# Edge messages weighted in full by VectorE, so that the segment sum has 130 columns in place of 258

### Which function is being tuned?

```python
for _ in range(3): g = lightgcn(g, src, dst)           # mean of the senders' rows
x = layernorm(x + g)
fs, fr = flux_mlp(x[src]), flux_mlp(x[dst])            # 128 columns: 64 x 2 directions
flux_send = einsum('ecd,ed->ec', fs.reshape(n_e, 64, 2), nvec)
flux_recv = einsum('ecd,ed->ec', fr.reshape(n_e, 64, 2), nvec)
a = a_mlp((x[src] + x[dst]) * 0.5)                     # 64 columns
flux = 0.5 * (flux_send + flux_recv) - 0.5 * a * (x[src] - x[dst])
out = layernorm(x + x + segment_sum(flux, dst))
```

### Which lines change?

The node table gets `alw x` and `alb x` in place of x (alw, alb: weight and shift of the a-layer norm) and two columns of ones side by side, 322 columns; x itself is stored apart (X1). Per step, VectorE multiplies both flux directions by the normals in one operation, adds them, subtracts `alb x`, and after the a-layers forms `alw x * w` and subtracts it. The sum takes columns w, message and normals: 130. `done` and `finish` put the node's own terms in with fewer operations. In `later_layers` the ring of rows goes from 6 to 4, ScalarE's copy of x goes, and VectorE makes the two products.

```diff
-W5 = 4 * C + 2
+W5, SC = 5 * C + 2, 2 * C + 2
-RN = 6
-X_Y, X_X, X_F0, X_F1 = 0, C, 2 * C, 3 * C + 1
+RN = 4
+X_Y, X_F0, X_N, X_F1, X_W, X_B = 0, C, 2 * C, 2 * C + 2, 3 * C + 2, 4 * C + 2
+S_W, S_U, S_N = 0, C, 2 * C
...
@@ later_layers, VectorE
+                for to, by in ((X_W, alw_b), (X_B, alb_b)):
+                    oi.link(dve.tensor_tensor(row[:, slot, :, to:to + C], xn[:, slot, :, :], by[:, :].unsqueeze(1).broadcast_to([P, 2, C]), ALU.mult))
...
@@ edge_pass, TensorE
-                        mm = pe.matmul(raw_ps[h.b % 2][q * NW:(q + 1) * NW, :], sel[:, h.b, t, :], rows[:, h.b, t, :],
+                        mm = pe.matmul(raw_ps[h.b % 2][q * NW:(q + 1) * NW, :], sel[:, h.b, t, :], rows[:, h.b, t, 0:SC],
...
@@ edge_pass, VectorE, flux
-                for d, at in ((0, X_F0), (1, X_F1)):
-                    own_f = rows[:, h.b, :, at:at + C + 1]
-                    dve.tensor_tensor(own_f, own_f, et[:, h.b, 2 + d, :].unsqueeze(2).broadcast_to([P, TL, C + 1]), ALU.mult)\
-                        .then_inc(sems["order_v"], 1)
-                dve.wait_ge(sems["order_v"], 2 * h.c + 2)
-                to = rows[:, h.b, :, X_F0:X_F0 + C]
-                dve.tensor_tensor(to, to, rows[:, h.b, :, X_F1:X_F1 + C], ALU.add).then_inc(sems["v_made"], 1)
+                both = rows[:, h.b, :, X_F0:X_F1 + C].rearrange("p t (d c) -> p t d c", d=2)
+                dve.tensor_tensor(both, both, et[:, h.b, 2:4, :].rearrange("p d t -> p t d").unsqueeze(3).broadcast_to([P, TL, 2, C + 1]), ALU.mult)\
+                    .then_inc(sems["order_v"], 1)
+                dve.wait_ge(sems["order_v"], 2 * h.c + 1)
+                to = rows[:, h.b, :, X_F0:X_F0 + C]
+                dve.tensor_tensor(to, to, rows[:, h.b, :, X_F1:X_F1 + C], ALU.add).then_inc(sems["order_v"], 1)
+                dve.wait_ge(sems["order_v"], 2 * h.c + 2)
+                dve.tensor_tensor(to, to, rows[:, h.b, :, X_B:X_B + C], ALU.subtract).then_inc(sems["v_made"], 1)
...
@@ edge_pass, VectorE, scale
+                own_x = rows[:, h.b, :, X_W:X_W + C]
+                dve.tensor_tensor(own_x, own_x, w, ALU.mult).then_inc(sems["weighed"], 1)
+                dve.wait_ge(sems["weighed"], h.c + 1)
                 dve.wait_ge(sems["v_made"], h.c + 1)
-                dve.tensor_tensor(rows[:, h.b, :, X_F1:X_F1 + C], w, rows[:, h.b, :, X_X:X_X + C], ALU.mult).then_inc(sems["scaled"], 1)
+                to = rows[:, h.b, :, X_F0:X_F0 + C]
+                dve.tensor_tensor(to, to, own_x, ALU.subtract).then_inc(sems["scaled"], 1)
```

More of the change, by code:

```diff
@@ L194, in build_program @@
     BASE_F = scratch("bases_f", (RR * ER // SUB,))
-    ACC = scratch("node_sums", (NP, W5))
+    ACC = scratch("node_sums", (NP, SC))
     top = ExitStack()
@@ L231, in build_program @@
                 nc.all_engine_barrier()
[L232 to L235, removed]
+                later_layers(nc, A, XP2, XP3, x_parts, rcnt, src_at, near_at, values, x, T5, X1, Y3, eps_col, ident,
+                             fWh, fbh, fWo, fbo, flw, flb, aWh, alw, alb)
+            edge_pass(nc, T5, X1, Y3, ET, NEAR16, BASE, BASE_F, ACC, ident, eps_col, aWh, abh, aWo, abo, cnt, alw, alb, out)
+            finish(nc, ACC, T5, X1, out, cnt, alw, alb)
             nc.all_engine_barrier()
@@ L1110, in from_item, with later_layers @@
     return not isinstance(it.n, int) or it.n >= n
-def later_layers(nc, A, XP2, XP3, parts, rcnt, src_at, near_at, values, x, T5, Y3, eps_col, ident,
-                 fWh, fbh, fWo, fbo, flw, flb, aWh):
+def later_layers(nc, A, XP2, XP3, parts, rcnt, src_at, near_at, values, x, T5, X1, Y3, eps_col, ident,
+                 fWh, fbh, fWo, fbo, flw, flb, aWh, alw, alb):
     with semaphores(nc) as sem_, ExitStack() as ctx:
@@ L1134, in later_layers @@
         flw_b, flb_b = sb("flw", [P, 2 * C]), sb("flb", [P, 2 * C])
+        alw_b = sb("alw", [P, C])
+        alb_b = sb("alb", [P, C])
         acc = [ctx.enter_context(nc.psum_tensor(f"two_acc{i}", [P, 512], F32)) for i in range(2)]
@@ L1146, in later_layers @@
         cleared, loaded, setup = sem("cleared"), sem("loaded"), sem("setup")
-        names = "squares rooted normed turned x_ready h_ready m_ready y_ready y_done o_ready o_used sq_ready var2 std_ready row_done y3_done x_copied"
+        names = "squares rooted normed turned x_ready h_ready m_ready y_ready y_done o_ready o_used sq_ready var2 std_ready row_done y3_done"
         sems = {k: sem(k) for k in names.split()}
         row_stored = [sem(f"row_stored{b}") for b in range(RN)]
-        n_loaded = 16 * (2 * 8 + 3 + 2)
+        n_loaded = 16 * (2 * 8 + 5 + 2)
         block = ctx.enter_context(nc.Block())
@@ L1168, in _ @@
                 act.dma_start(wo[r, :], fWo).then_inc(loaded, 16)
-            for t, a in ((bo, fbo), (flw_b, flw), (flb_b, flb)):
+            for t, a in ((bo, fbo), (flw_b, flw), (flb_b, flb), (alw_b, alw), (alb_b, alb)):
                 act.dma_start(t[:, :], a.partition_broadcast(P)).then_inc(loaded, 16)
@@ L1195, in node @@
                 act.activation(xT[:, :], tp, ACT.Copy).then_inc(sems["x_ready"], 1)
-                if from_item(it, RN):
-                    act.wait_ge(row_stored[it.slot], 32 * it.turn)
-                act.activation(row[:, it.slot, :, X_X:X_X + C], xn[:, it.slot, :, :], ACT.Copy).then_inc(sems["x_copied"], 1)
                 for i in range(3):
@@ L1220, in store @@
                 sp.wait_ge(sems["y3_done"], it.n + 1)
-                sp.wait_ge(sems["x_copied"], it.n + 1)
                 sp.wait_ge(sems["row_done"], it.n + 1)
@@ L1226, in store @@
                 sp.dma_start(T5.rearrange("(j p) c -> p j c", p=P)[:, bass.ds(it.at, 2), :], row[:, it.slot, :, :])\
+                    .then_inc(row_stored[it.slot], 16)
+                sp.dma_start(X1.rearrange("(j p) c -> p j c", p=P)[:, bass.ds(it.at, 2), :], xn[:, it.slot, :, :])\
                     .then_inc(row_stored[it.slot], 16)
@@ L1240, in _ @@
             for b in range(RN):
-                sp.wait_ge(row_stored[b], 32 * len(range(b, PAIRS, RN)))
+                sp.wait_ge(row_stored[b], 48 * len(range(b, PAIRS, RN)))
         @block.tensor
@@ L1337, in _ @@
             oi = Chain(dve, item_order)
-            for at in (X_F0 + C, X_F1 + C):
-                oi.link(dve.memset(row[:, :, :, at:at + 1], 1.0))
+            oi.link(dve.memset(row[:, :, :, X_N:X_N + 2], 1.0))
             oi.link(dve.memset(ones[:, :], 1.0))
@@ L1358, in _ @@
                     step(Chunk(r, 2 * PARTS + 1 + p, 2 * PARTS))
-            LINKS, FIRST_LINKS = 24, 10
+            LINKS, FIRST_LINKS = 26, 10
             def flux(m, slot, turn, b2, full):
@@ L1365, in flux @@
                 if full:
-                    dve.wait_ge(row_stored[slot], 32 * turn)
+                    dve.wait_ge(row_stored[slot], 48 * turn)
                 dve.wait_ge(sems["y_ready"], m + 1)
@@ L1400, in norm @@
                 if from_item(it, RN):
-                    dve.wait_ge(sems["x_copied"], it.n - RN + 1)
+                    dve.wait_ge(row_stored[it.slot], 48 * it.turn)
                 oi.link(dve.tensor_reduce(xw[:, :, :], sums, AX, ALU.add))
@@ L1619, in layer_norm, with edge_pass @@
     o.link(dve.tensor_tensor(h, h, wide(stat), ALU.mult))
-def edge_pass(nc, T5, Y3, ET, NEAR16, BASE, BASE_F, ACC, ident, eps_col, aWh, abh, aWo, abo, cnt, alw, alb, out):
+def edge_pass(nc, T5, X1, Y3, ET, NEAR16, BASE, BASE_F, ACC, ident, eps_col, aWh, abh, aWo, abo, cnt, alw, alb, out):
     LAG = 4
@@ L1640, in edge_pass @@
         ssq = sb("ssq", [P, 2, TL])
-        raw_rows, seg = sb("raw_rows", [P, 4, W5]), sb("seg", [2 * NW, RB, W5])
+        raw_rows, seg = sb("raw_rows", [P, 4, SC]), sb("seg", [2 * NW, RB, SC])
         base_i = sb("base_i", [1, SUBS + 2], I32)
@@ L1660, in edge_pass @@
         bh = sb("bh", [P, 3])
-        node_sums, own = sb("node_sums", [P, 2, W5]), sb("own", [P, 2, W5])
+        node_sums, own = sb("node_sums", [P, 2, SC]), sb("own", [P, 2, W5])
+        x_own = sb("x_own", [P, 2, C])
         res, mix, done_sq = sb("res", [P, 2, C]), sb("mix", [P, 2, C]), sb("done_sq", [P, 2, C])
@@ L1666, in edge_pass @@
         mp = [ps(f"mp{i}", [P, 4 * P]) for i in range(2)]
-        raw_ps = [ps(f"raw{b}", [P, 512])[:, 0:W5] for b in range(2)]
-        fold_ps = ps("fold_ps", [P, 512])[0:2 * NW, 0:W5]
+        raw_ps = [ps(f"raw{b}", [P, 512])[:, 0:SC] for b in range(2)]
+        fold_ps = ps("fold_ps", [P, 512])[0:2 * NW, 0:SC]
         names = ("cleared loaded setup order_a order_b ramps issued y_made tp_made sel_made h0_made h1_made h2_made m1_made m2_made "
-                 "zp_made zp_used sq_made ssq_made std_made order_v v_made scaled raw_made raw_out edge_set fold_made seg_out stored padded storing base_in "
+                 "zp_made zp_used sq_made ssq_made std_made order_v v_made weighed scaled raw_made raw_out edge_set fold_made seg_out stored padded storing base_in "
                  "done_in done_used done_squares done_rooted done_made done_out order_c")
```

(54 more changed lines are left out.)

### What did one profiled run look like?

The page is one execution under the profiler, slowest core; times in us unless marked ns, Lnnn a source line. Parts: engine busy times, 40 slices in busy tenths (PEclk is TensorE's granted clock), DMA queues, the critical chain, the costliest instruction groups (busy, mean ns, idle before and its releaser), DMA issues. The chain is left out here.

```text
span 7771.7 us, 157885 instructions
## 1 busy us (share of the span) xinstructions
PE 5977.4 (77%) x50020; PEld 4561.0 (59%) x50222; DVE 4121.5 (53%) x8134; ACT 2669.7 (34%) x5093; POOL 5783.5 (74%) x5108
## 2 busy tenths in 40 slices
PE   2799999899999999566667666766666667666665
PEld 2699999899999999334334333444344334343433
DVE  7899989522224444444545545544554455445544
ACT  0698889400001111233333333333333333333332
POOL 5788888577766665677777777777777777777774
PEclk7899999999999999677788887888787887788887
DMA  5343433566656565444444444444444444444443
GB/s 139 135 146 129 147 129 146 180 227 219 219 207 208 197 223 183 107 118 126 128 131 130 127 127 127 129 131 128 127 128 126 127 129 129 127 128 127 128 127 85
DMA packets 573042, 1132.76 MB, mean 146 GB/s; under 512 B 302681, under 2 KB 381829, under 8 KB 555267
## 3 DMA queue, kind: packets, MB, share of 16 engines
q0 software_dynamic: 214272, 513.07, 25.6%
q1 hardware_dynamic: 342966, 583.43, 21.5%
q10 hardware_dynamic: 15197, 28.99, 1.3%
HBM read 920.47 MB, written 204.50 MB: 145 GB/s over the span
## 5 line engine op out<-in xcount | busy, mean ns | idle before, releaser
L1769 POOL DMA_INDIRECT edge_rows<-node_table,edge_et x3224 | 3558.6, 1104 | 984.5 <-issue 947.3
L1786 PE MATMUL edge_tp<-ident,edge_yc 128*128 128x128 f32 x1612 | 593.6, 380 | 1414.2 <-ACT edge_h L1864 1378.4
L815 POOL DMA_INDIRECT two_rows<-x_parts,src_at x1120 | 1089.6, 973 | 573.1 <-issue 355.4
L1290 PE MATMUL two_acc<-x_parts,two_win 128*128 128x192 bf16 x16072 | 1398.0, 248 | 43.3 <-issue 26.2
L1290 PEld LDWEIGHTS two_acc<-x_parts,two_win 128*128 128x128 fp8e4 x16072 | 1353.0, 99 | 57.2 <-issue 45.4
L1978 DVE TENSOR_REDUCE edge_ssq<-edge_sq 128x8 f32<-128x512 f32 x403 | 276.4, 686 | 2032.1 <-ACT edge_sq L1871 2032.1
L1858 ACT ACTIVATE edge_yc<-edge_rows 128x512 f32<-128x512 f32 x403 | 253.6, 630 | 3124.5 <-DMA edge_rows<-node_table,edge_et 3090.6
L1797 PE MATMUL edge_mp<-edge_h,edge_W 128*128 128x512 f32 x1612 | 1268.8, 933 | 1.7 <-ACT edge_h L1864 1.7
L1786 PEld LDWEIGHTS edge_tp<-ident,edge_yc 128*128 128x128 f32 x1612 | 307.8, 191 | 1590.2 <-issue 1382.4
L1048 ACT ACTIVATE one_win<-one_count 128x784 fp8e4<-128x784 f32 x1312 | 1070.7, 825 | 132.3 <-PE one_count L999 67.1
L815 POOL DMA_INDIRECT one_rows<-x_parts,src_at x560 | 875.1, 1563 | 170.6 <-issue 170.6
(11 more groups left out here) (324 smaller groups left out, 6924.9 us busy)
## 6 DMA issues: line engine op xcount, KB each, us to landing
two_win<-adjacency SPq DMA_DIRECT2D x82, 3136.0 KB
adjacency<-one_win SPq DMA_DIRECT2D x41, 3136.0 KB
edge_near<-near_ids SPq DMA_DIRECT2D x403, 192.0 KB
edge_rows<-node_table,edge_et POOLq DMA_INDIRECT x3224
node_sums<-edge_seg SPq DMA_DIRECT2D x806, 32.2 KB
two_rows<-x_parts,src_at POOLq DMA_INDIRECT x1120
edge_yd<-y_parts SPq DMA_DIRECT2D x806, 12.0 KB
node_table<-two_row SPq DMA_DIRECT2D x49, 258.0 KB, 11.6
```

What stands on the lines that cost most here:

```text
L815: pool.indirect_dma_start(rows[:, b % 2, e, :], None, XP.rearrange("p (j c) -> (p j) c", c=3 * C), bass.IndirectOffsetOnAxis(ap=src_at[:, ...
L1290: mm = pe.matmul(acc[b][:, half * 3 * C:(half + 1) * 3 * C], win[:, b, half, j, :].bitcast(FP8), now[:, j, :], start=(j == 0), stop=(j == ...
L1769: pool.indirect_dma_start(rows[:, h.b, t, :], None, T5, bass.IndirectOffsetOnAxis(ap=et[:, h.b, 0, t:t + 1].bitcast(I32), axis=0))\
L1786: pe.matmul(to, yc[:, h.b % 2, 2 * pr:2 * pr + 2, :].rearrange("p t c -> p (t c)"), ident[:, :], is_transpose=True, start=True, stop=False)
```

### What were the times without the change?

| | before |
|---|---|
| median of 3 runs | 7775.54 us (7768.09 to 7782.59) |
| profiled execution, its time and span | 7774.1 us, 7771.7 us |
| busy: PE, PEld, DVE, ACT, POOL | 77%, 59%, 53%, 34%, 74% |
| 400 to 1100 us: busy PE, DVE, POOL; granted clock | 685.91, 644.55, 585.79 us; 1.00 |
| 1100 to 2700 us | 1527.14, 679.14, 1114.49 us; 0.98 |
| 4500 to 5500 us (edge stage) | 699.04, 503.39, 783.06 us; 0.80 |
| 7500 to 7772 us (its end and the finish) | 161.98, 122.43, 149.14 us; 0.78 |

### Faster or slower?

The edit cost 0.8% of the run time.

The changed kernel takes 7840.5 us, median of 8 runs (7834.45 to 7846.22), against 7779.81 us for the kernel before in its 8 runs: ratio 1.008, 95% interval 1.0069 to 1.0091, so 0.8% slower. The profiled execution spans 7836.5 us at a mean granted clock of 0.857.

The account below looks back on a forecast made before the run. The prediction took GpSimd's back-to-back row gathers, 11.24 us a step, as the bound. Gather delays of 0.38 us less 0.07, over 403 steps, gave +125 us, of which half was taken; the finish sheds 2 to 3 us: 7,835 us, range 7,670 to 7,990.

Parts of the forecast that it names:

- GpSimd's gathers bound the edge stage, and the savings of TensorE and ScalarE are hidden: Edge stage: eight back-to-back gathers make a step 11.24 us, so work taken from TensorE and ScalarE comes off waiting engines.
- A longer row is hidden: Edge gathers: rows of 322 columns against 258 raise traffic by a quarter, with DMA engines half idle.
- VectorE operations between SBUF tiles hold up gathers: Edge stage: such operations delay the gather beginning under them; without this, the time stays near 7,770 us.
- Starts that fall at random over the 1.25 us from one gather to the next: Edge gathers: an operation of length w costs about w x w / 2.5, 0.19 us for each added 0.69 us.
- The other added operation, the last subtract of the scaling: Scaling in the edge stage: one of two added 0.69 us VectorE operations, claimed to cost 0.19 us a step.
- the strongest way to a faster kernel: Edge stage: products move past the sixth gather's start, its 0.68 us delay falls to about 0.3: 7,622 us; faster 0.25.
- The sum gave +125 us: Edge stage: 0.38 us for two added operations less 0.07 for merged products, +0.31 us x 403 steps; half taken.
- The finish would shed 2 to 3 us: Finish: eight short operations fewer, 2 to 3 us saved.

Follow-up runs that it names:

- run 162: Not a run label: 162 counts bf16 comparisons. "That run" is the changed kernel with one input of all five flux and scaling operations from PSUM: 7310.42 us.

### Why was the prediction right, and where its sum was luck?

The kernel got 60.7 us slower (7779.81 to 7840.5 us), and the main cause is one added VectorE operation of 0.69 us per step, the subtract of `alb x` from the flux. It runs when one of GpSimd's row gathers begins, both its inputs are in SBUF, and the gather waits for its end: 0.20 us for 402 gathers in 403 steps, 80.8 us. With one input of that subtract read from PSUM (a tile of zeros, so the term is left out), at the same place and length, the kernel took 7767.3 us, 73 less. The rest of the change gives back some 12 us by that run, some 20 by 80.8 less 60.7.

- **GpSimd's gathers bound the edge stage, and the savings of TensorE and ScalarE are hidden: right.** TensorE's busy time fell by 295 us and ScalarE's by 96 us over the span; GpSimd's busy and issue time still filled 1003 us of a 1000 us window (789.4 + 213.6, cut at its edges).

- **A longer row is hidden: right, and it even helped.** With the node-table rows of the kernel before widened from 258 to 322 columns and nothing else changed in the edge stage, the kernel took 7739.95 us, ratio 0.995 (0.9934 to 0.9967). The shortest and the median gather stayed 942 and 946 ns.

- **VectorE operations between SBUF tiles hold up gathers: right.** With one input of all five operations of the flux and the scaling moved to PSUM, as many operations at the same lengths, the kernel took 7310.42 us (one run) and the mean gather fell from 1125 to 962 ns. A delayed gather ends 0.816 us after the end of the operation that held it, and an undelayed one takes 0.946 us, so it waits about 0.13 us after its start. The Trainium skill, page SBUF — State Buffer, section Who interferes with whom, states that a VectorE instruction with two SBUF inputs contends with a GpSimd instruction that reads SBUF; these runs agree (576 us of delays with, 51 without). The same section infers that a `tensor_tensor` leaves the issuing of GpSimd's DMAs alone; for these indirect gathers the runs show the opposite, 80.8 us behind one subtract. That the gather's read of its row numbers is what waits is not shown apart.

- **Starts that fall at random over the 1.25 us from one gather to the next, so that each of the two added operations costs 0.19 us a step: wrong step, and the sum came out by luck.** The starts are locked to the operations. The flux products (1.23 us) catch 402 gathers in 403 steps; a gather so caught ends 0.82 us after their end, the next one begins 0.30 us later and waits 0.13 us after that, 1.25 us behind the products' end. The add runs from 0.03 to 0.73 us behind that end, the subtract from 0.76 to 1.45. So the add never delays this gather, and the subtract does nearly every time, by 1.45 - 1.25 = 0.20 us. In nearly all steps of the run the gather behind the products starts 1.121 to 1.130 us after their end. That the formula also gave 0.19 is chance.

- **The other added operation, the last subtract of the scaling, was given 0.19 us too: wrong, its hold cost nothing net.** Gathers waited 77.0 us for it, but with one of its inputs in PSUM the kernel took 7856.72 us, and was no faster for it (the changed kernel took 7840.5): the flux products' delays rose by 85 us. A gather let go before the products only comes under them sooner and is freed at the same moment. What the operation does by moving the products 0.7 us later is not shown apart.

- **The added 0.7 us would move the flux products past the sixth of a step's eight gathers and save 153 us, the strongest way to a faster kernel: half right.** The products did move past the sixth gather, whose delays fell from 311 to 105 us over the run; but the seventh's rose from 191 to 378 and the eighth's from 1 to 86. The products' own delays fell by 72 us, from 459.8 to 387.9, and the two subtracts added more than that.

- **The sum gave +125 us, and half of it was taken because the mechanism was unsure: right in number for another reason.** The mechanism was there in full, and the hold of one of the two operations cost nothing net.

- **The finish would shed 2 to 3 us: near.** From its first VectorE operation on nodes to the end of the span it is 22.7 us before and 19.5 after, 3.2 less. From the start of the last gather to that operation it is 59.4 us before and 56.1 after, another 3.3 that the prediction had not counted.

What stays open is how the 13 us by which the gathers grew less than the subtract's 80.8 (67.7 measured) divide between the longer row, the merged products and the later flux; the widening alone gave 36 us less, and the parts move each other's phases.

### What carries over to other kernels?

Where GpSimd's indirect gathers bound a stage, count VectorE's operations with two inputs in SBUF that run while gathers are issued: an operation off the critical path by its own engine can still be on it through the gather that it holds. Look at the trace for which operation's end the long gathers follow; delays of neighbouring gathers replace each other, so what counts is the last operation that catches one, and taking away an earlier hold may give nothing (7856.72 against 7840.5 us here). Reading one operand from PSUM took the delay away without shortening the operation (7310.42 us, in one run, with all five so).

### What did the runs show of the hardware that was not expected?

- A gather of 128 rows takes 946 ns on GpSimd whether the row has 1032 or 1288 bytes, and 0.30 us pass between two of them.
- The hold has an exact shape: 637 of 639 delayed gathers before and 1,150 of 1,152 after end 0.816 us, within 0.04, after the end of a VectorE operation. An operation of the same kind and length with one PSUM input holds none: the first operation of the scaling ran 0.14 us after the start of 332 gathers of the changed kernel, and none of them was delayed by 30 ns. It is not quite a rule: with the last subtract of the scaling reading its second input from PSUM, 100 gathers, nearly all begun under it, had small delays, 6.9 us in all, that fit no operation's end, and with all five operations so there were 28, 2.3 us.
- With those five operations changed, 63 gathers still waited for VectorE's bf16 comparison (a `tensor_scalar`: one tensor input and a column of scalars, 0.53 us on average in that run), 7.6 us in all. The Trainium skill, page SBUF — State Buffer, section Who interferes with whom, lists `tensor_scalar` among the operations that can contend with GpSimd, in its two-port modes; the delays agree with that, but no run shows the mode. Held were gathers that began 0.06 to 0.33 us after the comparison's start; none of the 33 that began earlier, from 0.12 us before it to 0.05 us after, was held, and the runs don't tell why.
- The hold seems to work both ways: in that run 162 of the 403 bf16 comparisons took over 0.50 us, up to 0.72, where the shorter ones took about 0.48, and 156 of the 162 ended 1.18 to 1.20 us after the start of a gather. That VectorE waits for the gather there is read from these times alone.
- Widening a gathered row by 25% made the kernel 0.5% faster through shorter delays (508.7 to 472.5 us): the bytes gathered rose, and no instruction of the edge stage was taken out.
